# A vision transformer block on one core: one order of stages across tiles, units apart, tiles of 6, 6, 6, 4 groups

## The chip, the cores and the metric

The kernel runs on one core of a Trainium2 chip. A core has TensorE (PE in the rows, its weight loads are PEld), VectorE (DVE), ScalarE (ACT), GpSimd (POOL) and SyncE (SP), which here only issues DMAs. Each engine takes its own instructions strictly in the order in which they were written, and they meet through semaphores. TensorE reads SBUF and writes PSUM, which has eight banks; VectorE and ScalarE read PSUM back. TensorE runs at 1.2 or 2.4 GHz, whichever is granted. The metric is the device time of one execution in microseconds (us), as a median of several runs.

## The reference, cut to what matters

```python
def reference(x, cls_tok, ...):            # x: 64 images, 3 x 96 x 96, float32
    # tokens: image and four shifted copies, 16 x 16 patches, 36 a picture, 3840 features
    tn = (t - mu) * rsqrt(var + EPS) * ln_gamma + ln_beta
    h = concat(cls_tok, einsum("bnp,pd->bnd", tn, W) + b)            # 64 x 37 x 192
    # attention with one head of 192
    q, k, v = split(layernorm(h) @ W_attn)
    h = h + softmax(q @ k.T / sqrt(192)) @ v
    # block with a router
    n = ln(layernorm(h)); s = sigmoid(n @ Wr + br)
    # 6 of 37 tokens with the lowest score: attention with 12 heads; the others: a mix with the pooled tokens
    attn_out = mha(n)[selected] @ Wo + bo
    mix_out = (n + s * pooled(s, n)) @ Wm + bm
    h2 = layernorm(h) + where(selected, attn_out, mix_out)
    return h + h2 + gelu(ln(h2) @ W1 + bf1) @ W2 + bf2               # 64 x 37 x 192
```

Everything is float32. The whole forward pass is computed on the core; the host only rearranges inputs.

## The kernel before, in words

**Tiling.** Three images of 37 tokens make a *group* of 111 tokens, which lie on 111 partitions. The 64 images are 22 groups, the last of which to be counted holds one image. Groups are put into two *units* (0 and 1), up to three groups each, and both units together are a *tile*. There are four tiles, `TILES` (line 33): 2+2 groups in the first, 3+3 in the other three. All stages of one unit work in buffers of that unit, and in three PSUM banks of that unit (`bank(u, k)`). Two more banks, `spare(n)`, are taken in turn by the stages that belong to no chain of a unit: `patch`, `up` and `down`.

**Stages of a unit.** For each tile and unit, one after another, each being a few instructions on several engines:
- `squares` (ScalarE, line 448) and `patch` (TensorE, line 886, 8 matmuls of a group; ScalarE copies the result out) read the pixels, then `sums` and `token` (VectorE, lines 590 to 630, with a power on GpSimd, line 379) make the tokens `h`.
- `norm1` (VectorE, line 615) normalises, `flip1` transposes on TensorE (line 875), `uv`, `score`, `weigh`, `attend` are the first attention.
- `norm2`, `flip2`, `project`, `router`, `rank`, `pool`, `pick`, `query`, `logits`, `shares`, `flip3`, `context`, `out`, `scatter` are the routed part, and `norm3` (line 615 again, from `hid`) with `flip4` (line 875, copied out at line 784) ends the unit's chain.
- `up` (lines 1042 and 1043, six per unit, a GELU on ScalarE at line 533) and `down` (line 1054, one per group, added by VectorE at line 791 and sent out by SyncE at line 344) are the feed-forward part. They depend only on the end of the unit's chain and may run much later.

**What sets the order.** It is written out by hand as lists of names. `turns` (line 234) walks through them on every engine and calls that engine's part of the stage, so one list is the order of all five engines. There is one list per tile (a *turn*). A turn holds the whole chain of both units of its tile. Between them stand `up` and `down` of the tile before, and `next_squares` and `next_patch` of the tile behind; the last turn also has the feed-forward part of its own tile (`last_up`, `last_down`). In each list unit 1 follows unit 0 by a stage or two, and a turn ends with `flip4.1`, and the next one begins with `sums.0`.

**Loading.** SyncE's list is apart from this (lines 292 to 349). It first issues all weights and tile 0's pixels, `x_col` for the matmuls and `x_row` for the squares. Then, per tile, it waits until a unit's patches and squares are done and loads the next tile's pixels for that unit into the same buffers; then it sends the outputs of the tile before. `rows` (line 866) folds two scales and offsets into the weights `wz` and `w1`, once, in the first turn.

## Time and profile before

| | |
|---|---|
| median of 3 runs | 423.47 us (422.48 to 424.69) |
| the profiled execution, its own time | 420.79 us |
| its span in the profile | 419.0 us |
| TensorE busy | 367.8 us, 88% of the span |
| VectorE busy | 214.8 us, 51% |
| ScalarE busy | 174.4 us, 42% |
| GpSimd busy | 71.9 us, 17% |
| granted clock of TensorE, mean | 0.95 of full speed |
| DMA | 27.61 MB |

The share of busy time says which engine is the scarce one, and not where it waits. The span is the time from the first instruction to the last; the profiled execution's own time is 1.8 us longer. "PEclk" is the clock granted to TensorE as a share of 2.4 GHz, averaged over a stretch: 1.00 is 2.4 GHz throughout, 0.50 is 1.2 GHz throughout.

### The profile page before, as it was taken

The page shows a single profiled execution, that of the slowest core. Times are in us where ns is not written, and L with a number is a line of the kernel's source. Part 1 is how long each engine was busy: PE and PEld are TensorE (multiplying, and loading weights), DVE is VectorE, ACT ScalarE, POOL GpSimd, SP SyncE. Part 2 cuts the span into 40 slices and gives each one's busy share as a digit, 9 for nine tenths or more (in the row PEclk, how much of TensorE's full clock was granted, in tenths as well). Part 3 has the DMA queues.
Part 4 walks back from the last instruction along what each step waited for, and adds up shares of the span by engine and source line. Part 5 has one row for each costly group of instructions (what it writes and reads, how often), then busy time and mean ns, then how long its engine had stood idle before and what let it go on. Part 6 is the DMA issues. An engine that isn't in the chain of part 4 may idle for free.

```text
span 419.0 us, 6557 instructions
## 1 busy us (share of the span) xinstructions
PE 367.8 (88%) x2024; PEld 302.6 (72%) x2024; DVE 214.8 (51%) x779; ACT 174.4 (42%) x570; POOL 71.9 (17%) x81
## 2 busy tenths in 40 slices
PE   3997989997689899998969899999969879989996
PEld 2996667786567667897747577899837646878686
DVE  3524755465661436487473346467566255767301
ACT  2143126453326845342324866342333835550420
POOL 3001100130320112130320110140221020421200
PEclk9899889999659799999989999999999989999999
...
GB/s 185 241 245 227 225 223 100 2 195 78 219 1 2 0 2 2 0 19 187 156 160 3 0 0 2 0 11 33 10 0 2 0 1 1 2 25 10 18 8 41
DMA packets 9852, 27.61 MB, mean 66 GB/s; under 512 B 681, under 2 KB 5201, under 8 KB 9099
## 3 DMA queue, kind: packets, MB, share of 16 engines
...
q8 instruction: 16, 0.26, 0.3%
q14 instruction: 17, 0.14, 0.1%
...
## 4 chain that ended last, share of the span: by engine, by line
PE 66%; issue 7%; DVE 7%; ACT 6%; SPq 5%; DMA 4%; POOL 3%; DVEq 0%; ACTq 0%; POOLq 0%
PE ps L886 11%; PE ps L1054 9%; PE ps L1042 5%; DMA wz<-in_wz_dram 4%; PE ps L875 4%; PE ps L1043 4%; PE ps L900 4%; SPq L302 3%; PE ps L942 3%; PE ps L941 3%; PE ps L908 2%; PE ps L921 2%; PE ps L963 2%; PE ps L1029 2%; PE ps L1014 2%
## 5 line engine op out<-in xcount | busy, mean ns | idle before, releaser
L886 PE MATMUL ps<-w_eff,x_col 120*111 120x193 f32 x320 | 56.7, 331 | 1.3 <-DMA x_col<-in_x_col_dram 1.3
L886 PEld LDWEIGHTS ps<-w_eff,x_col 120*111 120x111 f32 x320 | 53.0, 178 | 1.9 <-DMA x_col<-in_x_col_dram 1.6
L1054 PE MATMUL ps<-w,late 128*111 128x192 f32 x264 | 45.2, 327 | 0.1
L1042 PE MATMUL ps<-z2T,w 97*128 97x333 f32 (+1 forms) x96 | 38.7, 489 | 6.3 <-ACT late L533 6.3
L1054 PEld LDWEIGHTS ps<-w,late 128*111 128x111 f32 x264 | 42.4, 176 | 0.6 <-issue 0.2
L1043 PE MATMUL ps<-z2T,w 96*128 96x333 f32 (+1 forms) x96 | 36.9, 469 | 0.0
L875 PE MATMUL ps<-cst,e 111*96 111x111 f32 x132 | 22.0, 282 | 15.5 <-DVE e L615 14.8
L448 ACT ACTIVATE x_row<-x_row 111x588 f32<-111x588 f32 (+1 forms) x88 | 34.0, 392 | 2.5 <-DMA x_row<-in_x_row_dram 2.5
L875 PEld LDWEIGHTS ps<-cst,e 111*96 111x96 f32 x132 | 15.0, 135 | 24.4 <-DVE e L615 20.0
L533 ACT ACTIVATE late<-ps 128x333 f32<-128x333 f32 (+1 forms) x48 | 19.7, 424 | 31.1 <-PE ps L1043 30.9
L1042 PEld LDWEIGHTS ps<-z2T,w 97*128 97x128 f32 x96 | 19.2, 219 | 13.6 <-ACT late L533 10.4
L379 POOL TENSOR_TENSOR sc<-sc,cst 111x3 f32<-111x3 f32 (+1 forms) x16 | 13.1, 816 | 84.7 <-DVE sc L611 73.2
L1043 PEld LDWEIGHTS ps<-z2T,w 96*128 96x128 f32 x96 | 21.4, 223 | 7.9 <-issue 1.3
L391 POOL TENSOR_TENSOR sc<-sc,cst 111x6 f32<-111x6 f32 (+1 forms) x8 | 10.0, 1245 | 90.7 <-DVE sc L611 90.7
L431 ACT ACTIVATE raw<-ps 111x193 f32<-111x193 f32 x22 | 7.3, 332 | 41.2 <-PE ps L886 33.8
L826 PE MATMUL ps<-late,gb 120*111 120x192 f32 x72 | 16.0, 377 | 8.1 <-DMA late<-in_w_tok_dram 5.3
L397 POOL TENSOR_TENSOR tmp<-tmp,late 111x576 f32<-111x576 f32 (+1 forms) x8 | 9.7, 1211 | 72.2 <-DVE tmp L715 72.2
L615 DVE TENSOR_SCALAR e<-h,mv,sc 111x192 f32<-111x192 f32 x44 | 14.2, 376 | 14.7 <-POOL sc L391 8.0
L900 PE MATMUL ps<-eT,w_qk 96*96 96x333 f32 (+1 forms) x64 | 20.5, 471 | 0.4 <-issue 0.4
L826 PEld LDWEIGHTS ps<-late,gb 120*111 120x111 f32 x72 | 14.1, 208 | 8.5 <-issue 8.4
L791 DVE TENSOR_TENSOR base<-ps,base 111x192 f32<-111x192 f32 x22 | 7.6, 351 | 24.1 <-PE ps L1054 19.2
L511 ACT ACTIVATE probs<-ps,lsc 108x111 f32<-108x111 f32 x44 | 14.9, 367 | 11.9 <-DVE lsc L735 11.9
...
## 6 DMA issues: line engine op xcount, KB each, us to landing
x_row<-in_x_row_dram SPq DMA_DIRECT2D x6, 1260.0 KB, 13.2
x_col<-in_x_col_dram SPq DMA_DIRECT2D x6, 1248.8 KB, 9.1
...
x_row<-in_x_row_dram SPq DMA_DIRECT2D x2, 840.0 KB, 22.8
x_col<-in_x_col_dram SPq DMA_DIRECT2D x2, 832.5 KB, 17.1
...
```

The lines of the kernel that those rows point to most:

```text
L379: g.tensor_tensor(dst[:, 0:n], src[:, 0:n], half[:, 0:n], ALU.pow).then_inc(s[ready], US)
L448: a_.activation(part, part, ACT.Square, scale=n ** 0.5, accum_out=sq[u][:, g, c:c + 1])\
L511: a_.activation(pr[u][:, k, :], bank(u, c)[0:HS, g * GT:(g + 1) * GT], ACT.Exp, bias=lsc[u][:, 1, k:k + 1], scale=DH ** -0.5, accum_out=ls ...
L533: a_.activation(gelu_t[u][:, m, 0:t.tok(u)], spare(m)[:, 0:t.tok(u)], ACT.Gelu).then_inc(s["gelu_done"], UP)
L615: v.tensor_scalar(e[u][:, g, :], src[u][:, g, :], mv[u][:, g, 0:1], sc[u][:, r, g:g + 1], ALU.subtract, ALU.mult).then_inc(s[name], t.gs(u ...
L826: norms = t.matmul(bank(0, 1)[0:GT, 0:D], beta[j][k].broadcast_to((KP, GT)), w_slot[j][k], start=(j == 0 and k == 0), stop=(j == CH - 1))
L875: last = t.transpose(bank(u, banks[c])[0:DH2, g * GT:(g + 1) * GT], src[u][:, g, c * DH2:(c + 1) * DH2], ident[0:GT, 0:GT])
L886: last = t.matmul(spare(k)[0:GT, 0:WCOL], x_col[u][:, j, g * GT:(g + 1) * GT], w_eff[:, j, :], start=(j == 0), stop=(j == CH - 1))
L900: last = t.matmul(bank(u, 2 - 2 * m)[0:DH2, 0:tile.tok(u)], w_qk[:, c, m * DH2:(m + 1) * DH2], eT[u][0:DH2, c, 0:tile.tok(u)], start=(c == ...
L1042: t.matmul(o, w1[:, 0, m * 128:(m + 1) * 128], z2T[u][:, 0, 0:tile.tok(u)], start=True, stop=False)
L1043: t.matmul(o, w1[0:DH2, 1, m * 128:(m + 1) * 128], z2T[u][0:DH2, 1, 0:tile.tok(u)], start=False, stop=True)\
L1054: last = t.matmul(spare(k)[0:GT, 0:D], gelu_t[u][:, m, g * GT:(g + 1) * GT], w2[:, m, :], start=(m == 0), stop=(m == FC - 1))
```

## The change

It does four things.
1. Tiles have 6, 6, 6 and 4 groups. The group with one image is now in the last tile.
2. The lists are new. There is a prologue and then one list per tile, but a list is no longer closed. The chain of a tile runs on into the next list: `prev_` names a stage of the tile before, `old_` one of the tile before that, `next_` one of the tile behind. `up` and `down` are now such stages as well, so `turns` no longer has its special cases.
3. What the new order would otherwise overwrite is given its own place: the statistics `bn` and `mv` have three slots per unit, one for each of the three normalisations.
4. `qk` and `rows`, once in the first turn, use the two spare banks.

The instructions, their number and their shapes are the same per group; each engine has the same stages to do. ScalarE's list has 24 loads of an activation table where it had 22, since GELU and exponential now alternate in other places.

```diff
-TILES = [[2, 2], [3, 3], [3, 3], [3, 3]]
+TILES = [[3, 3], [3, 3], [3, 3], [2, 2]]
...
-TURN = """
-    sums.0 up.0 token.0 up.1 up.2 norm1.0 sums.1 up.3 flip1.0 up.4 token.1 up.5 uv.0 norm1.1 up.6 flip1.1 score.0 up.7 uv.1
...
+TURN_2 = """
+    sums.0 patch.3 prev_logits.1 old_down.2 prev_flip3.0 prev_shares.1 old_down.3 prev_context.0 patch.4 token.0
+    prev_out.0 prev_flip3.1 prev_scatter.0 old_down.4 prev_norm3.0 prev_context.1 patch.5 sums.1 prev_flip4.0 old_down.5
...
+ORDERS = [PROLOGUE, TURN_0, TURN_1, TURN_2, TURN_3]
...
-        bn = per_unit("bn", [GT, GROUPS, 6])
-        mv = per_unit("mv", [GT, GROUPS, 2])
+        bn = per_unit("bn", [GT, 3, GROUPS, 6])
+        mv = per_unit("mv", [GT, 3, GROUPS, 2])
...
+            steps = {"old": -2, "prev": -1, "next": 1, "after": 2}
+            for n, order in enumerate(ORDERS):
+                for name, k in items(order):
+                    tile = max(0, n - 1)
+                    when, _, rest = name.partition("_")
+                    if when in steps:
+                        name, tile = rest, tile + steps[when]
                     t = Tile(eng, tile)
...
-                    first[i, u, g] = a, (1 if (i, u, g) == (0, 1, 1) else GI)
+                    first[i, u, g] = a, (1 if (i, u, g) == (NT - 1, 1, 1) else GI)
...
-            def normalise(t, u, src, r, name):
+            def normalise(t, u, no, src, r, name):
                 for g in range(t.n(u)):
-                    v.tensor_scalar(e[u][:, g, :], src[u][:, g, :], mv[u][:, g, 0:1], sc[u][:, r, g:g + 1],
+                    v.tensor_scalar(e[u][:, g, :], src[u][:, g, :], mv[u][:, no, g, 0:1], sc[u][:, r, g:g + 1],
...
             def qk(tile, _):
                 pe.wait_ge(s["d_attn"], 16)
+                spare_free(0, "qk_ev", 1)
...
-                if n >= 2:
-                    pe.wait_ge(s["rows_ev"], n - 1)
                 src, k, lo, hi = ROW_PARTS[n]
+                spare_free(n, "rows_ev", n + 1)
```

**Place one: VectorE where turn 1 meets turn 2, unit 0.** `hid0` and `e0` are unit 0's; `mom0`, `raw0`, `h0` belong to the tokens of the next tile. Lines of the changed kernel are four or five higher. Before, from `e1` of `norm3.1` to `norm1.0`:

```order
L615 TENSOR_SCALAR e1<-hid1,mv1,sc1 111x192 x3
L784 COPY z2T1<-ps 96x333
L590 TENSOR_REDUCE mom0<-sq0 111x3
...
L599 TENSOR_SCALAR mom0<-mom0 111x3
L621 SCALAR_TENSOR_TENSOR mom0<-mom0 111x3
L626 SCALAR_TENSOR_TENSOR tmp0<-colsum,mom0,tok_bias 111x192 x3
L630 SCALAR_TENSOR_TENSOR h0<-raw0,mom0,tmp0 111x192 x3
L605 BN_STATS bn0<-h0 111x6 x3
L608 BN_AGGR mv0<-bn0 111x2 x3
L611 TENSOR_SCALAR sc0<-mv0 111x3
L615 TENSOR_SCALAR e0<-h0,mv0,sc0 111x192 x3
```

The same tokens in the changed kernel, from `token.0` to `norm1.0`:

```order
L631 SCALAR_TENSOR_TENSOR tmp0<-colsum,mom0,tok_bias 111x192 x3
L635 SCALAR_TENSOR_TENSOR h0<-raw0,mom0,tmp0 111x192 x3
...
L756 COPY prT1<-ps 111x324
L780 TENSOR_TENSOR hid0<-hid0,ps 111x192 x3
...
L620 TENSOR_SCALAR e0<-hid0,mv0,sc0 111x192 x3
L762 TENSOR_TENSOR probs1<-ps,cst 96x648
L768 TENSOR_REDUCE ctxT1<-probs1 96x108
...
L789 COPY z2T0<-ps 96x333
L796 TENSOR_TENSOR base_0_1<-ps,base_0_1 111x192
L620 TENSOR_SCALAR e0<-h0,mv0,sc0 111x192 x3
```

The next tile's tokens of unit 0 were made behind the last copy of the tile before; now they are made before `scatter.0` (line 780) of the tile before, and only `norm1.0` is left behind `flip4.0`.

**Place two: TensorE at the same seam.** L875 (now L880) are the transposes of `flip4` and `flip1`, L1042 with L1043 (L1047 with L1048) one `up`, L886 (L891) patches, L1054 (L1059) a `down`. Before, from the last patches to `uv.0`, the `up`s that repeat left out:

```order
L886 MATMUL ps<-w_eff,x_col1 111x193 x16
L875 MATMUL ps<-cst,e0 96x111 x6
L875 MATMUL ps<-cst,e1 96x111 x6
L1042 MATMUL ps<-z2T0,w1 128x333
L1043 MATMUL ps<-z2T0,w1 128x333
...
L900 MATMUL ps<-eT0,w_qk 96x333 x4
```

Changed, from `flip3.1` of the tile before:

```order
L1010 MATMUL ps<-cst,probs1 111x108 x6
L1034 MATMUL ps<-ao0,pickT0 111x192 x3
L1059 MATMUL ps<-w2,late 111x192 x6
L1019 MATMUL ps<-prT1,late 96x108 x6
L891 MATMUL ps<-w_eff,x_col1 111x193 x8
L880 MATMUL ps<-cst,e0 96x111 x6
...
L1027 MATMUL ps<-wo,ctxT1 72x192
L1028 MATMUL ps<-wo,ctxT1 72x192
L1047 MATMUL ps<-z2T0,w1 128x333
L1048 MATMUL ps<-z2T0,w1 128x333
...
L905 MATMUL ps<-eT0,w_qk 96x333 x4
```

Both `flip4` used to stand together with only `up`s behind them. Now unit 0 has ended its chain while unit 1 is still at `context`, and patches and `down`s of two tiles back stand between the steps.

**Place three: ScalarE in the routed part of turn 1.** L533 (L537) is the GELU of an `up`, L490 (L494) the exponential of `project`. Changed:

```order
L537 ACT_TABLE_LOAD
L537 ACTIVATE late<-ps 128x333
L435 ACTIVATE late<-ps 111x386 x3
L494 ACT_TABLE_LOAD
L494 ACTIVATE sc0<-late 111x3
```

Before, this exponential had one table load before it in a turn, for unit 0; now a GELU has moved between the units, and each has one.

## Rows read from the trace of the kernel before

**Rows 1.** Ten stretches of the span: us, busy of each engine, clock, DMA share, GB/s.

```profile
0.00:30.00 30.00, 21.89 (x114) 21.43 (x115) 11.56 (x28) 8.12 (x25) 3.41 (x17) 0.94 0.96 224
30.00:60.00 30.00, 24.47 (x112) 18.36 (x111) 16.49 (x58) 8.02 (x32) 3.84 (x5) 0.89 1.01 229
60.00:100.00 40.00, 35.96 (x235) 31.14 (x234) 21.87 (x81) 20.72 (x90) 6.66 (x7) 1.00 0.44 105
100.00:150.00 50.00, 41.84 (x187) 34.55 (x186) 23.11 (x90) 23.01 (x70) 8.10 (x9) 0.76 0.22 52
150.00:200.00 50.00, 47.32 (x297) 39.92 (x296) 31.24 (x113) 21.59 (x80) 9.86 (x8) 1.00 0.22 49
200.00:250.00 50.00, 43.36 (x209) 32.01 (x208) 22.75 (x94) 26.82 (x81) 9.03 (x9) 0.97 0.26 62
250.00:300.00 50.00, 49.10 (x320) 43.52 (x319) 30.92 (x110) 19.08 (x71) 9.68 (x9) 1.00 0.04 12
300.00:340.00 40.00, 31.55 (x158) 22.88 (x157) 18.64 (x74) 20.60 (x52) 7.89 (x8) 0.99 0.00 1
340.00:393.00 53.00, 49.75 (x293) 39.99 (x293) 35.56 (x128) 21.64 (x60) 12.06 (x11) 0.97 0.04 11
393.00:419.00 26.00, 22.52 (x115) 18.82 (x113) 2.64 (x7) 4.82 (x11) 1.35 (x1) 0.98 0.07 20
```

**Rows 2.** Timeline of the start, TensorE and ScalarE: start us, us, engine, what, [idle before].

```profile
30.74 0.49 PE L844 MATMUL ps<-w_eff,gb 120*111 120x192 f32 x2
32.49 5.50 PE L886 MATMUL ps<-w_eff,x_col 120*111 120x193 f32 x32 [1.26 <-DMA x_col<-in_x_col_dram]
41.25 4.29 PE L866 MATMUL ps<-wz,cst 96*97 96x386 f32 x8 [1.87 <-DMA wz<-in_wz_dram]
...
24.61 0.69 ACT L448 ACTIVATE x_row<-x_row 111x588 f32<-111x588 f32 x1 [2.46 <-DMA x_row<-in_x_row_dram]
```

**Rows 3.** Page, DMA issues: pixels of a unit, KB each.

```profile
x_row<-in_x_row_dram SPq DMA_DIRECT2D x6, 1260.0 KB, 13.2
x_col<-in_x_col_dram SPq DMA_DIRECT2D x6, 1248.8 KB, 9.1
...
x_row<-in_x_row_dram SPq DMA_DIRECT2D x2, 840.0 KB, 22.8
x_col<-in_x_col_dram SPq DMA_DIRECT2D x2, 832.5 KB, 17.1
```

**Rows 4.** Stretch while the weights stream in.

```profile
14.00:31.00 17.00, 17.00 (x103) 16.87 (x101) 8.30 (x20) 6.08 (x24) 0.00 (x0) 0.97 1.03 244
```

**Rows 5.** Timeline of the seam of turns 0 and 1.

```profile
104.61 0.55 PE L875 MATMUL ps<-cst,e 111*96 111x111 f32 x4
...
107.51 1.26 DVE L615 TENSOR_SCALAR e<-hid,mv,sc 111x192 f32<-111x192 f32 x2 [0.62 <-POOL sc L379]
108.54 1.14 PE L875 MATMUL ps<-cst,e 111*96 111x111 f32 x4 [3.38 <-DVE e L615]
...
117.01 0.96 DVE L615 TENSOR_SCALAR e<-h,mv,sc 111x192 f32<-111x192 f32 x3 [1.10 <-POOL sc L379]
117.44 1.62 PE L875 MATMUL ps<-cst,e 111*96 111x111 f32 x6 [1.14 <-DVE e L615]
```

**Rows 6.** Stretch from logits.1 of turn 1 to norm1.1 of turn 2.

```profile
181.00:224.00 43.00, 36.61 (x200) 29.90 (x199) 28.94 (x92) 15.79 (x59) 10.64 (x10) 0.96 0.55 125
```

**Rows 7.** A group on ScalarE: form, count, busy us, mean ns, idle before.

```profile
L533 ACT ACT_TABLE_LOAD x11 | 14.1, 1283 | 6.0 <-PE ps L1043 5.9
```

**Rows 8.** Timeline of TensorE at full clock: 32 patch records; 12 of a down.

```profile
175.81 2.12 PE L1054 MATMUL ps<-w,late 128*111 128x192 f32 x12
...
199.19 5.42 PE L886 MATMUL ps<-w_eff,x_col 120*111 120x193 f32 x32
```

**Rows 9.** SyncE's queue behind the first outputs.

```profile
178.40 10.78 SPq L344 DMA_DIRECT2D out_dram<-base  x4
189.22 0.34 SPq L298 DMA_DIRECT2D x_col<-in_x_col_dram  x1
```

More of the change, by code:

```diff
@@ L69 @@
 NGB = 2 * CH * SH + CH + 1
-PROLOGUE = "attn.0 start.0 squares.0 squares.1 patch.0 patch.1 bias.0"
-FIRST_TURN = """
-    sums.0 patch.2 token.0 squares.2 patch.3 squares.3 qk.0 rows.0 norm1.0 sums.1 rows.1 flip1.0 token.1 rows.2
-    uv.0 score.0 norm1.1 rows.3 weigh.0 flip1.1 attend.0 uv.1 score.1 next_squares.0 next_patch.0 norm2.0 weigh.1 flip2.0
-    attend.1 project.0 norm2.1 router.0 rank.0 flip2.1 next_squares.1 next_patch.1 pool.0 project.1 pick.0 router.1 rank.1
-    query.0 next_squares.2 next_patch.2 pool.1 pick.1 logits.0 query.1 logits.1 shares.0 next_squares.3 next_patch.3
-    shares.1 flip3.0 next_patch.4 flip3.1 context.0 next_squares.4 context.1 out.0 scatter.0 next_patch.5 out.1 norm3.0
-    scatter.1 next_squares.5 flip4.0 norm3.1 flip4.1
@@ new lines @@
+"""
+TURN_3 = """
+    sums.0 prev_flip3.1 prev_context.0 patch.2 token.0 prev_out.0 squares.3 prev_context.1 prev_scatter.0 patch.3
+    prev_norm3.0 prev_out.1 sums.1 old_down.3 prev_flip4.0 prev_scatter.1 norm1.0 prev_up.0 prev_up.1 prev_up.2 flip1.0
+    token.1 prev_up.3 prev_norm3.1 uv.0 prev_flip4.1 norm1.1 prev_up.4 prev_up.5 flip1.1 score.0 weigh.0 uv.1 old_down.4
+    score.1 attend.0 weigh.1 old_down.5 prev_up.6 norm2.0 prev_up.7 flip2.0 attend.1 prev_up.8 project.0 router.0 norm2.1
+    prev_down.0 flip2.1 pool.0 rank.0 project.1 router.1 pick.0 rank.1 prev_up.9 query.0 pick.1 logits.0 pool.1 query.1
+    prev_down.1 shares.0 logits.1 prev_down.2 flip3.0 prev_up.10 shares.1 context.0 flip3.1 prev_up.11 out.0 context.1
+    scatter.0 norm3.0 prev_down.3 out.1 prev_down.4 flip4.0 scatter.1 prev_down.5 up.0 up.1 up.2 norm3.1 up.3 flip4.1 up.4
+    up.5 up.6 up.7 up.8 up.9 up.10 up.11 down.0 down.1 down.2 down.3
@@ L577, in rows @@
                 dst, _, lo, hi = ROW_PARTS[n]
-                at_ = bank(1, 1 + n % 2)[DH2:DH2 + 1, 0:hi - lo]
+                at_ = spare(n)[DH2:DH2 + 1, 0:hi - lo]
                 v.tensor_tensor(dst[DH2:, 0, lo:hi], at_, dst[DH2:, 0, lo:hi], ALU.add).then_inc(s["rows_ev"], 1)
```

81 lines of the change are left out of this document (37 added, 44 removed).

## The prediction

> **What bounds the kernel now.** I read the page first: TensorE is busy 88% of the span and no other engine more than 51%. TensorE has to do the same matmuls afterwards, so what can be won is only what it loses now. I therefore cut the span into ten stretches and wrote beside each how long TensorE sits idle and how low its clock is [rows 1]. As a measure of loss I take (stretch minus PE busy) plus (1 minus PEclk) times the stretch. The second part is rough, since a low clock costs only while TensorE works. This gives
>
> - 0 to 30: 8.1 + 1.8 = 9.9 us (start of the DMAs, effective weights)
> - 30 to 60: 5.5 + 3.3 = 8.8 (head of turn 0)
> - 60 to 100: 4.0 + 0 = 4.0 (rest of turn 0)
> - 100 to 150: 8.2 + 12.0 = 20.2 (seam of turns 0 and 1, first attention)
> - 150 to 200: 2.7; 250 to 300: 0.9 (routed parts of turns 1 and 2)
> - 200 to 250: 6.6 + 1.5 = 8.1 (seam of turns 1 and 2, first attention)
> - 300 to 340: 8.4 + 0.4 = 8.8 (seam of turns 2 and 3, first attention)
> - 340 to 393: 3.3 + 1.6 = 4.9; 393 to 419: 3.5 + 0.5 = 4.0 (the end)
>
> Together 72.3 us; 419.0 - 72.3 leaves 346.7 us of work at full clock, which I hold fixed. Half of the loss, 37.1 us, lies in the three stretches that begin with a seam. The routed parts, where patches stand between the steps, lose almost nothing. So the bound is TensorE, and the loss is how badly it is covered at the seams.
>
> The timeline of the first seam shows why [rows 5]. `flip4.0` is issued at 104.61, `flip4.1` waits 3.38 us for `norm3.1` on VectorE, and VectorE begins `norm1.0` only at 117.01: 9.5 us after `norm3.1`, because the whole of `sums.0` and `token.0` and two trips to GpSimd stand between them. In these 12.8 us TensorE has transposes and, by the list, four narrow `up`s. The granted clock of the whole stretch from 100 to 150 is 0.76, so about half of it is at 1.2 GHz, after TensorE had become sparse [rows 1]. The seam of turns 1 and 2 has more `up` to put there and its clock stays at 0.97, so it loses less.
>
> **The change part by part.** The sum is made against the profiled execution, span 419.0, its own time 420.79.
>
> *Seams.* VectorE now makes the next tile's tokens before it ends the old tile's chain (place one), and TensorE has patches, `down`s and `up`s between the steps (place two). The 9.5 us between `norm3` and `norm1` shrink to a copy and one normalisation. What is late next? All the work of a seam on VectorE is still to be done: from `logits.1` to `norm1.1` it is busy 28.9 us in 43.0 [rows 6]. TensorE's list for the same stages now holds two patches, four `down`s, six `up`s, four sets of transposes, the two `flip3`, `context`, `out`, `scatter` and `uv.0`. A patch is 2.6 us (5.42 for 32 records, a patch being 16) and a `down` 2.0 [rows 8]; the rest by its columns at the same rate is an estimate of 19 us, so 32 us in all. VectorE's 28.9 just fit below it, but each of the powers on GpSimd leaves VectorE waiting about 1.1 us [rows 5], where nothing else of its list may pass. I take 4 us of loss per seam with the attention behind it. Bounds: 1 us (all is covered) and 8 us (as now).
>  - 200 to 250: 8.1 to 4.0, -4.1. 300 to 340: 8.8 to 4.0, -4.8; there the tile is the small one and both `old_down` and `prev_up` are at hand.
>  - 100 to 150: 20.2 to 7. The `up`s are full-width now, as the tile before has six groups, and two patches stand in front of them. I expect the clock to hold as it does in 200 to 250, which takes away most of the 12.0. I leave 3 us more than at the other seams because no `down` is ready before the first `up`s. -13.2; bounds -3 (the clock falls again) and -17.
>
> *Start.* Tile 0 has six groups, so four loads grow by 420.0, 420.0, 416.3 and 416.3 KB [rows 3], 1.71 MB together; at 244 GB/s [rows 4] that is 7.0 us for all four, 1.7 to 1.8 each. The first `x_col` stands ahead of the weights: the end of `start`, at 31.2 now [rows 2], moves to 33.0. One patch follows. The second `x_col` lands at 32.49 now, as the wait there shows [rows 2]; three of the four grown loads are up to it, +5.3, so 37.8. TensorE idles about 2.2 us and then has three patches until 45.7. Against now, that is 2.5 us late after two more patches of work. `wz` comes at 41.25 + 7.0 = 48.3, and `rows.0` now stands behind `uv.0` and `score.0`, later than that: the 1.87 us wait for it goes. Net +0.6 us. But six groups have to pass the head of turn 0 with only `rows`, and from `attend` on one patch, as cover, and there are 4 next patches instead of 6 in the rest of the turn. The head loses 8.8 us with four groups; I add 4 for six. Sum for the first three stretches +4.6; bounds -2 and +12. The longer latencies of bigger instructions are partly paid by TensorE's own being bigger.
>
> *Inside the turns.* `up`s have moved between `project` and `router`, and with them GELU beside an exponential (place three). ScalarE loads a table 24 times instead of 22. Each load is 1.28 us [rows 7], and it now sits in front of the exponential of the router, for which `rank` waits. 150 to 200 and 250 to 300 lose 3.6 now; I take 6.0, +2.4; bounds 0 and +8.
>
> The Trainium skill, "ScalarE: Activation LUTs", section "What ACT_TABLE_LOAD costs", says that a switch is about 1283 ns of load and about 1380 ns of drain, 2.66 us in all. The trace agrees on the 1283 ns, and has the drain nowhere as a row of its own. By the page two more switches are 5.3 us of ScalarE and by the row 2.6; on TensorE's path the sum would be some 3 us longer at most.
>
> *Queue of SyncE.* The pixels of the last tile are loaded behind all outputs of the first one, as now: the queue sat 10.8 us at the first outputs before that load could be issued [rows 9]. Those outputs now end early in turn 2, with `old_down.5`, and `next_squares.0` follows about five TensorE stages (some 7 us) later, while such a pair of loads takes 9 to 13 us [rows 3]. ScalarE will sit some 3 us there. `uv.0`, `flip4.1` and two `up`s keep TensorE busy meanwhile, so I put nothing; without this cover it is +3, which I keep within the +8 above.
>
> *The end.* After the last `flip4.1` fewer and narrower `up`s and four `down`s remain. They are TensorE's own work and move nothing in the loss: 4.9 and 4.0 to 4.5 and 3.8, -0.6.
>
> *The rest* (three slots of statistics, spare banks for `qk` and `rows`, the one-image group at the end) changes no instruction's size. The extra wait for a free spare bank in `rows` is on an eviction that was waited for before as well. Zero.
>
> Sum: -4.1 - 4.8 - 13.2 + 4.6 + 2.4 - 0.6 = -15.7. Span 403.3, the profiled execution 405.1. The median of the runs is 2.7 above the profiled execution before, and I take a part of that as its luck: forecast 406.
>
> **The rivals.**
>
> *The seams vanish altogether* (chance 0.20). For it: 250 to 300 loses 0.9 us with patches between the steps, and the new seams look like it. Against it: VectorE's 28.9 us under 32. The time: seams at 1, 1 and 3 us instead of 4, 4 and 7 is -10, and start and inside at +2 and 0 is -5: 391.
>
> *The change doesn't do what it says* (0.14): VectorE becomes the bound at a seam. Its 28.9 us and six trips to GpSimd of 1.1 us are 35.5 us against TensorE's 32; this costs 3.5 a seam, and each wait in order on one engine makes the next one late, so that seams end at 7 or 8 us as now, and only the clock of 100 to 150 is gained. -8 there, +5 at the start, +2 inside: 420.
>
> *Slower* (0.12). One mechanism: the head of turn 0 starves and falls to 1.2 GHz. Place: 33 to 80 us. TensorE idles for `x_col`, then does short bursts between the steps of six groups. In 100 to 150 the same pattern had a clock of 0.76 and cost 20.2 us; over a head with 30 us of work, at 1.2 GHz throughout, it costs 30 us and some 5 of waits instead of 8.8, so +26, and the seam behind it, which has no `down`s, goes on at the low clock (-3 instead of -13.2). 420.8 + 26 - 3 - 8.9 + 2 = 437; with half of the head at 1.2 GHz, +13, it is 424. I take 430. It decides from 10 us more in the head than now, about 19 us of loss there. Against it: the present head is granted 0.89 in spite of several waits.
>
> **How the numbers follow.** Forecast 0.54, the rivals 0.20, 0.14 and 0.12. A change of this kernel can be told from none from about 0.5%, so "faster" is below 421.4. All of the forecast and of the first rival and half of the second are faster: 0.54 + 0.20 + 0.07 = 0.81. Within: the other half of the second, 0.07. Slower: the third, 0.12. The range should reach past 391 only little and up to the second rival: 389 to 421.
>
> **What would show it.** In the profile of the changed kernel: the wait of TensorE for `e` before `flip4.1`, 3.38 us at the first seam now [rows 5], falls below 2. The clock in the 50 us behind the first seam is above 0.9. Patches of unit 1 start at about 38 us after a wait for `x_col`. VectorE waits for GpSimd as often as now, while TensorE works. Idle time of TensorE within the routed part grows a little, before `rank`. The prediction is wrong if the head of turn 0 shows a clock below 0.75, or if a wait of ScalarE for `x_row` shows up on TensorE's path in turn 2.

## The result and the profile after

The changed kernel takes 374.52 us as a median (374.06 to 375.83), the kernel before 422.98 us in the same comparison. The ratio is 0.886, with an interval of 0.882 to 0.890: 11.4% less time. Forecast were 406 us and a range of 389 to 421. The direction was right, the size was not: the change wins three times the 15.7 us of my sum. The profiled execution took 374.06 us, its span is 372.3. Of e1 to e5 below some executions were in a slower state of the chip, and what is worked out for e1, e2 and e5 goes by the others, while every median is of all runs.

The page of the changed kernel: the busy time of each engine with its share of the span, and, from the table of slices, TensorE's clock in tenths.

```profile
PE 346.9 (93%) x2024; PEld 291.1 (78%) x2024; DVE 218.3 (59%) x779; ACT 174.9 (47%) x572; POOL 72.5 (19%) x81
...
PEclk9699999999999999999999999999999999999999
```

After the first 20 us the clock never falls again. The stretches of the changed kernel, cut at about the same stages, with the same columns as [rows 1] (the row of the third seam reaches some 17 us further into the routed part than before, which can move at most its 0.6 us of loss between two places):

```profile
0.00:30.00 30.00, 19.04 (x92) 18.34 (x93) 11.65 (x28) 4.90 (x10) 3.40 (x17) 0.89 0.96 224
30.00:60.00 30.00, 27.74 (x159) 23.83 (x158) 14.86 (x54) 13.53 (x63) 3.43 (x4) 1.00 0.99 221
60.00:100.00 40.00, 39.83 (x240) 31.72 (x239) 25.73 (x108) 22.51 (x89) 7.58 (x6) 1.00 0.37 89
100.00:150.00 50.00, 46.48 (x271) 38.56 (x270) 33.78 (x111) 29.31 (x106) 12.07 (x11) 1.00 0.46 106
150.00:190.00 40.00, 39.51 (x240) 32.77 (x238) 22.24 (x94) 26.38 (x79) 8.57 (x7) 1.00 0.02 5
190.00:240.00 50.00, 46.88 (x266) 38.12 (x267) 34.26 (x116) 21.57 (x70) 9.98 (x10) 1.00 0.36 77
240.00:280.00 40.00, 39.79 (x258) 33.57 (x257) 27.37 (x97) 21.53 (x67) 9.67 (x8) 1.00 0.02 5
280.00:330.00 50.00, 49.37 (x275) 39.33 (x275) 30.12 (x123) 22.62 (x59) 11.31 (x12) 1.00 0.03 8
330.00:372.00 42.00, 38.30 (x237) 34.90 (x235) 18.27 (x54) 12.51 (x39) 6.50 (x7) 1.00 0.06 18
```

The measure of loss of the prediction, (stretch minus PE busy) plus (1 minus PEclk) times the stretch, gives for these rows, beside the same places before and the step of the forecast:

| place | before | after | moved | forecast | missed by |
|---|---|---|---|---|---|
| start and turn 0 (0 to 100) | 22.7 | 14.3 + 2.3 + 0.2 = 16.8 | -5.9 | +4.6 | 10.5 |
| the three seams | 20.2 + 8.1 + 8.8 = 37.1 | 3.5 + 3.1 + 0.6 = 7.2 | -29.9 | -22.1 | 7.8 |
| inside turns 1 and 2 | 3.6 | 0.5 + 0.2 = 0.7 | -2.9 | +2.4 | 5.3 |
| the end | 8.9 | 4.0 | -4.9 | -0.6 | 4.3 |
| "work at full clock" | 346.7 | 343.6 | -3.1 | 0 | 3.1 |

The last column adds up to 31.0, the whole miss (403.3 forecast, 372.3 measured).

What TensorE still waits for, from the waits of the changed kernel (us in total, times, longest):

```profile
PE ps L831 <- issue: 5.6, 1, 5.6
PE ps L831 <- DMA late<-in_w_tok_dram: 5.4, 1, 5.4
PE ps L891 <- DMA x_col<-in_x_col_dram: 1.5, 1, 1.5
PE ps L1027 <- DVE ctxT L768: 1.5, 2, 1.0
PE ps L926 <- ACT uT L435: 1.1, 1, 1.1
...
PE ps L880 <- DVE e L620: 0.5, 1, 0.5
```

Eleven of these microseconds are the first 15 us of the kernel, where the first weights arrive. A wait of 3.38 us for `e` stood at one `flip4.1` before [rows 5]; now all waits for `e` together are 0.5. The first seam, from the timeline of TensorE and then of VectorE (start us, us, engine, what, [idle before]):

```profile
116.99 1.23 PE L880 MATMUL ps<-cst,e 111*96 111x111 f32 x6
...
122.24 0.83 PE L1047 MATMUL ps<-z2T,w 97*128 97x333 f32 x2 [0.76 <-ACT late L537]
...
126.84 1.53 PE L880 MATMUL ps<-cst,e 111*96 111x111 f32 x12
...
116.56 0.96 DVE L620 TENSOR_SCALAR e<-hid,mv,sc 111x192 f32<-111x192 f32 x3
...
124.75 0.96 DVE L620 TENSOR_SCALAR e<-hid,mv,sc 111x192 f32<-111x192 f32 x3
125.63 2.04 DVE L620 TENSOR_SCALAR e<-h,mv,sc 111x192 f32<-111x192 f32 x3
```

The transposes of `flip4.0` are at 116.99; `norm3.1` is written from 124.75, 7.8 us later, which is slower than in the kernel before (2.9 us from `flip4.0` to `e` there, [rows 5]), because VectorE makes `token.1` in between. TensorE doesn't notice: six `up`s fill the time. And `norm1.0` follows at 125.63, 0.9 us behind `norm3.1` where it had been 9.5.

### The profile page after: what moved, and what is told of

It reads as the page before. It is cut to its first block and busy times, and to the rows that moved or that the text cites. A ratio compares the mean times of both kernels' runs of the same rounds, so it can differ in the third digit from the quotient of the medians.

```text
span 372.3 us, 6562 instructions
## 1 busy us (share of the span) xinstructions
PE 346.9 (93%) x2024; PEld 291.1 (78%) x2024; DVE 218.3 (59%) x779; ACT 174.9 (47%) x572; POOL 72.5 (19%) x81
## 5 line engine op out<-in xcount | busy, mean ns | idle before, releaser
L891 PE MATMUL ps<-w_eff,x_col 120*111 120x193 f32 x320 | 55.2, 327 | 1.5 <-DMA x_col<-in_x_col_dram 1.5
L891 PEld LDWEIGHTS ps<-w_eff,x_col 120*111 120x111 f32 x320 | 52.0, 175 | 2.0 <-DMA x_col<-in_x_col_dram 1.8
L1059 PE MATMUL ps<-w,late 128*111 128x192 f32 x264 | 46.4, 327 | 0.8 <-ACT late L537 0.8
L1059 PEld LDWEIGHTS ps<-w,late 128*111 128x111 f32 x264 | 42.5, 176 | 2.3 <-ACT late L537 1.3
L1047 PE MATMUL ps<-z2T,w 97*128 97x333 f32 (+1 forms) x96 | 33.4, 428 | 1.2 <-ACT late L537 0.8
L1048 PE MATMUL ps<-z2T,w 96*128 96x333 f32 (+1 forms) x96 | 32.6, 420 | 0.0
L537 ACT ACTIVATE late<-ps 128x333 f32<-128x333 f32 (+1 forms) x48 | 20.0, 426 | 24.4 <-PE ps L1048 24.2
L620 DVE TENSOR_SCALAR e<-h,mv,sc 111x192 f32<-111x192 f32 x44 | 17.3, 445 | 10.8 <-POOL sc L395 9.3
L831 PEld LDWEIGHTS ps<-late,gb 120*111 120x111 f32 x72 | 14.4, 212 | 11.6 <-issue 11.4
L1048 PEld LDWEIGHTS ps<-z2T,w 96*128 96x128 f32 x96 | 18.2, 190 | 6.6
L1047 PEld LDWEIGHTS ps<-z2T,w 97*128 97x128 f32 x96 | 16.1, 189 | 6.3 <-ACT late L537 1.6
L557 DVE SCALAR_TENSOR_TENSOR w_eff<-late,gb,w_eff 120x192 f32<-120x192 f32 x28 | 11.7, 419 | 15.7 <-ACT w_eff L435 14.8
L880 PE MATMUL ps<-cst,e 111*96 111x111 f32 x132 | 18.0, 260 | 1.0 <-DVE e L620 0.5
L880 PEld LDWEIGHTS ps<-cst,e 111*96 111x96 f32 x132 | 13.9, 126 | 6.1 <-issue 2.4
```

Of the source, the lines that this page charges most:

```text
L537: a_.activation(gelu_t[u][:, m, 0:t.tok(u)], spare(m)[:, 0:t.tok(u)], ACT.Gelu).then_inc(s["gelu_done"], UP)
L557: w = v.scalar_tensor_tensor(out=w_eff[:, j, 0:D], in0=w_slot[j][k], scalar=gamma[j][k], in1=w_eff[:, j, 0:D], op0=ALU.mult, op1=ALU.add)
L620: v.tensor_scalar(e[u][:, g, :], src[u][:, g, :], mv[u][:, no, g, 0:1], sc[u][:, r, g:g + 1], ALU.subtract, ALU.mult).then_inc(s[name], t. ...
L831: norms = t.matmul(bank(0, 1)[0:GT, 0:D], beta[j][k].broadcast_to((KP, GT)), w_slot[j][k], start=(j == 0 and k == 0), stop=(j == CH - 1))
L880: last = t.transpose(bank(u, banks[c])[0:DH2, g * GT:(g + 1) * GT], src[u][:, g, c * DH2:(c + 1) * DH2], ident[0:GT, 0:GT])
L891: last = t.matmul(spare(k)[0:GT, 0:WCOL], x_col[u][:, j, g * GT:(g + 1) * GT], w_eff[:, j, :], start=(j == 0), stop=(j == CH - 1))
```

## The experiments

Medians are of the kernel named; the kernel before, beside them, had 421 to 423 us. The changed kernel is 374.52, and "more" is against that. On the chip of e12 and e13 it took 375.20 (e14); against that their differences are 0.7 us smaller.

### The parts by themselves

**e1, the tiles alone.** The kernel before, its code and its lists.

```diff
-TILES = [[2, 2], [3, 3], [3, 3], [3, 3]]
+TILES = [[3, 3], [3, 3], [3, 3], [2, 2]]
```

> The old lists and code with tiles of 6, 6, 6, 4 groups; patches 4 and 5 and their squares of the first tile are added to the first list. Theory A (the new lists are what pays, because they put work of TensorE between the steps at every seam and in the head of turn 0): about as before, 415 to 425 us, with the clock of the 50 us behind the first seam higher than 0.76, since that seam's ups are full-width. Theory B (the sizes pay: six groups in the head give TensorE bigger pieces to hide VectorE's latencies, and the end is shorter): 395 to 405 us.

420.02 us (413.06 to 426.71), ratio 0.982 (0.967 to 0.996). That is 8 us, and by the interval anything from 2 to 14. The granted clock of 100 to 150 us is 0.90 in its trace, where it was 0.76 [rows 1].

**e2, the lists alone.** The changed kernel with the small tile first. The lists were fitted to it by leaving out the patches and `down`s that a small tile doesn't have, and putting them back in the last one, where `prev_flip3.1`, `prev_context.0` and a patch now also stand ahead of `sums.0`.

```diff
-TILES = [[3, 3], [3, 3], [3, 3], [2, 2]]
+TILES = [[2, 2], [3, 3], [3, 3], [3, 3]]
```

> The new lists and code with the old tiles of 4, 6, 6, 6 groups; patches and squares 4 and 5 of the last tile are added to the last list, and two downs at its end. Theory A: 378 to 388 us, most of the gain is kept. Theory B: 400 us or more, with the head of turn 0 losing 8 us or more and a loss in the last turn, since a six-group chain there has fewer downs beside it.

395.38 us (391.26 to 401.97), ratio 0.925 (0.914 to 0.936). The lists alone win 32 us, by the interval 27 to 36. Its three runs that count took 391.26, 393.09 and 395.38, so the tiles on top of the lists are worth about 19, where alone they won 8. The two intervals nearly allow that the parts simply add up, and the fitted list was not tuned, which makes 19 an upper bound. What is sure is that the lists carry the larger part.

**e3, the code without the new order.** The changed kernel's code (three slots of statistics, spare banks) with the tiles and the lists of the kernel before.

> The old lists and old tiles in the new code: three slots of statistics, spare banks for qk and rows. Both theories: 423 us within 1 us; the new places are only what the new order needs. If it is faster by more, the slots or the spare banks remove waits of their own.

422.28 us, ratio 0.999 (0.994 to 1.004). "The rest: zero" was right.

### The seam

**e4, the early tokens in the old order.** As e3, with the sums and tokens of the next tile moved ahead of the end of the chain.

```diff
-... out.1 norm3.0 scatter.1 next_patch.4 next_squares.5 next_patch.5 flip4.0 norm3.1 flip4.1
+... out.1 next_sums.0 norm3.0 scatter.1 next_token.0 next_patch.4 next_squares.5 next_patch.5 flip4.0 norm3.1 next_sums.1 next_token.1 flip4.1
```

> As the run before, but sums and token of the next tile stand ahead of the end of the old tile's chain, as the only change: VectorE's part of the new order at a seam, without new cover on TensorE. If what counts is VectorE's chain between norm3 and norm1 (my prediction's first step): 410 to 414 us, 3 to 4 us at each of three seams, the clock behind the first seam above 0.9. If cover on TensorE counts: 419 to 423 us, for norm3 and flip4 then come later by the time of a token stage.

424.10 us, ratio 0.997 (0.992 to 1.002): nothing, and the clock of 100 to 150 us is 0.80 and not above 0.9. The timeline of TensorE at its first seam says why:

```profile
102.72 0.55 PE L859 MATMUL ps<-cst,e 111*96 111x111 f32 x4
108.97 1.14 PE L859 MATMUL ps<-cst,e 111*96 111x111 f32 x4 [5.70 <-DVE e L599]
```

The wait ahead of `flip4.1` has grown from 3.38 [rows 5] to 5.70. VectorE's work has only been moved from behind it to ahead of it.

**e5, the reverse: the new order without the early tokens.** In turns 1 to 3 each `token.u` stands right before `norm1.u`.

```diff
-    prev_out.1 token.0 prev_norm3.0 sums.1 prev_flip4.0 prev_scatter.1 prev_up.0 prev_up.1 token.1 prev_up.2 prev_up.3
-    next_squares.1 prev_norm3.1 prev_up.4 prev_up.5 next_squares.2 norm1.0 prev_flip4.1 norm1.1 flip1.0 next_squares.3
+    prev_out.1 prev_norm3.0 sums.1 prev_flip4.0 prev_scatter.1 prev_up.0 prev_up.1 prev_up.2 prev_up.3
+    next_squares.1 prev_norm3.1 prev_up.4 prev_up.5 next_squares.2 token.0 norm1.0 prev_flip4.1 token.1 norm1.1 flip1.0 next_squares.3
```

> The changed kernel with token.0 and token.1 of each tile moved behind flip4.0 and flip4.1 of the tile before, right ahead of norm1.0 and norm1.1, as they stood before; TensorE's list is untouched. Theory A1 (what pays at a seam is the work that stands on TensorE; VectorE's order is second): 375 to 379 us. Theory A2 (the early tokens are what lets that work be used): each of three seams loses the length of a token stage, 3 to 4 us, and some clock: 385 us or more.

403.32 us (399.42 to 406.68). The two that count took 399.42 and 400.69, on average 25.5 more than with the early tokens. At the first seam, TensorE and then VectorE:

```profile
128.96 1.25 PE L861 MATMUL ps<-cst,e 111*96 111x111 f32 x6 [1.85 <-DVE e L601]
130.02 3.79 PE L1040 MATMUL ps<-w,late 128*111 128x192 f32 x12
136.09 3.99 PE L886 MATMUL ps<-eT,w_qk 96*96 96x333 f32 x8 [2.28 <-DVE eT L626]
...
127.52 1.96 DVE L601 TENSOR_SCALAR e<-h,mv,sc 111x192 f32<-111x192 f32 x3 [1.10 <-POOL sc L364]
...
134.58 0.96 DVE L601 TENSOR_SCALAR e<-h,mv,sc 111x192 f32<-111x192 f32 x3 [1.11 <-POOL sc L364]
```

Now the transposes of `flip1` are the ones that wait, and between the waits the matmuls run at half clock (`down` 3.79 us where it took 2.12, [rows 8]). So the early tokens are worth nothing in e4 and 25.5 us here.

**e6, the `down`s out of the seams.** `old_down`s of turns 2 and 3 moved to the end of the list before.

```diff
-    sums.0 patch.3 prev_logits.1 old_down.2 prev_flip3.0 prev_shares.1 old_down.3 prev_context.0 patch.4 token.0
+    sums.0 patch.3 prev_logits.1 prev_flip3.0 prev_shares.1 prev_context.0 patch.4 token.0
```

> The changed kernel with the downs of the tile before last (four in turn 2, three in turn 3) moved out of the seams to the end of the list before. Nothing else moves: the same work is done, but 8 us and 6 us of it no longer stand between the steps at two seams. Theory A1: those two seams lose 3 to 6 us each, 381 to 386 us. If order within VectorE is what matters: 375 to 377 us.

396.63 us (396.48 to 398.23), ratio 0.939 (0.933 to 0.944), 22.1 more, where I had expected 7 to 12. Waits that the `down`s had covered are open, on TensorE:

```profile
184.15 9.73 PE L1040 MATMUL ps<-w,late 128*111 128x192 f32 x48 [2.08 <-ACT raw L416]
...
202.31 2.47 PE L1000 MATMUL ps<-prT,late 111*96 111x108 f32 x12 [3.25 <-ACT prT L416]
```

The first row is also the `down`s themselves, four in one piece of 9.73 us ahead of the next steps of the chain. How much of the 22.1 us is this and how much the open waits was not told apart.

**e10, the `up`s out of the seam.** Those between `flip4.0` and `flip4.1` moved behind `flip4.1`; tokens, patches and `down`s stay.

```diff
-    prev_out.1 token.0 prev_norm3.0 sums.1 prev_flip4.0 prev_scatter.1 prev_up.0 prev_up.1 token.1 prev_up.2 prev_up.3
-    next_squares.1 prev_norm3.1 prev_up.4 prev_up.5 next_squares.2 norm1.0 prev_flip4.1 norm1.1 flip1.0 next_squares.3
+    prev_out.1 token.0 prev_norm3.0 sums.1 prev_flip4.0 prev_scatter.1 token.1
+    next_squares.1 prev_norm3.1 next_squares.2 norm1.0 prev_flip4.1 prev_up.0 ... prev_up.5 norm1.1 flip1.0 next_squares.3
```

> The changed kernel with the `up`s that stand between `flip4.0` and `flip4.1` of the finished tile moved behind `flip4.1` (six in turn 1, four each in turns 2 and 3); the patches, the `down`s and the early tokens of the next tile stay where they are. Only `norm3.1` is waited for by `flip4.1`, and its wait was 3.38 us in the kernel before. Theory A (the seam is cheap because steps of single units cover every wait of the chain, and each run of them that is moved away opens the wait behind it): TensorE waits 2 to 3.5 us ahead of each `flip4.1` and nothing is given back behind, since ScalarE's and VectorE's chain to `up` and `norm1` starts no earlier: +5 to +10 us, 380 to 385. Rival B (it is the early tokens and the patches that do it, the `up`s may stand anywhere in the seam): within 2 us of 374.5.

395.26 us (394.00 to 399.05), ratio 0.938 (0.931 to 0.945): 20.7 more, where I had put down 5 to 10. TensorE and VectorE at its first seam:

```profile
126.18 1.62 PE L861 MATMUL ps<-cst,e 111*96 111x111 f32 x6 [6.00 <-DVE e L601]
...
125.75 0.96 DVE L601 TENSOR_SCALAR e<-hid,mv,sc 111x192 f32<-111x192 f32 x3
```

I had taken the wait of the kernel before, 2 to 3.5 us. But with `token.1` ahead of `norm3.1` the wait without cover is 6.00, near the 5.70 of e4. All waits for `e` are 10.3 us here where they were 0.5, and the clock of the three seam rows is 0.90, 0.93 and 0.93 where it was 1.00. VectorE does the same work at nearly the same time (`norm3.1` is written from 124.75 in the changed kernel, from 125.75 here); whether it costs is decided by what TensorE's list holds meanwhile.

**e13, the first seam alone put back.** The chain of tile 0 ends in turn 0 again, and the tokens of tile 1 come behind it.

```diff
-    logits.1 next_squares.4 shares.0 next_patch.2 next_patch.3 shares.1 flip3.0
+    ... shares.1 flip3.0 flip3.1 context.0 next_patch.4 next_squares.5 context.1 out.0 scatter.0 next_patch.5 out.1 norm3.0 scatter.1 flip4.0 norm3.1 flip4.1
...
+    sums.0 prev_up.0 token.0 prev_up.1 prev_up.2 norm1.0 sums.1 prev_up.3 flip1.0 next_squares.0 token.1 ...
```

> The changed kernel with the first seam alone put back: the chain of tile 0 (`flip3.1` to `flip4.1`) ends in turn 0 with the last two patches of tile 1 between its steps, and turn 1 begins with the sums and tokens of tile 1 among four `up`s, as in the kernel before; the other two seams stay new. Predicted in my forecast for this seam: 13.2 us; the trace shows 16.7 between 100 and 150 us (20.2 before, 3.5 after). Theory A (the places add up, each seam with its own loss): +13 to +18 us, 387 to 393, waits for `e` at `flip4.1` and `flip1.0` near 110 to 125 us and a clock below 0.9 there. Rival B (part of the 20.2 us was the small tile and its narrow `up`s, not the order): +5 to +10, 380 to 385.

382.48 us (380.47 to 384.56): 8.0 more. Rival B has it. Its waits on TensorE and its stretch (columns as in [rows 1]):

```profile
121.54 1.61 PE L870 MATMUL ps<-cst,e 111*96 111x111 f32 x6 [3.95 <-DVE e L610]
...
131.04 1.23 PE L870 MATMUL ps<-cst,e 111*96 111x111 f32 x6 [1.25 <-DVE e L610]
...
100.00:150.00 50.00, 41.87 (x208) 32.66 (x207) 29.39 (x91) 22.95 (x87) 10.50 (x10) 0.86 0.45 105
```

The old seam on a tile of six groups, with full-width `up`s, costs 8.0 us of time. The 16.7 are by the measure of loss, so the two can't be set against each other as they are. By the same measure this row loses 8.1 + 7.0 = 15.1 us, 11.6 more than in the changed kernel, and 5.1 less than the 20.2 of the kernel before. So some 5 of the 16.7 came with the four groups ahead of the seam, which is one place where tiles and lists meet, and the other 11.6 by the measure are 8.0 in time.

### The clock

**e7, filler in the old seam.** The kernel before with 20 matmuls whose results nobody uses, between `flip4.0` and `flip4.1` of tile 0.

```diff
+                if tile.i == 0 and u == 1:
+                    pe.wait_ge(*evicted[0])
+                    for _ in range(20):
+                        t.matmul(spare(0)[0:GT, 0:WCOL], w_eff[:, 0, 0:GT], w_eff[:, 1, :], start=True, stop=True)
```

> The kernel before with 20 matmuls (40 records of 193 columns, about 6.5 us at 2.4 GHz) into a free spare bank ahead of flip4.1 of the first tile, where TensorE waited 3.38 us; their result is not used. It adds some 3 us of work behind that wait. If the low clock of 0.76 in the 50 us behind the first seam comes from TensorE having become sparse there, and costs 12 us as my sum had it: the clock rises above 0.9 and the time falls to 412 to 418 us in spite of the added work. If the clock is given by something else, or costs little since TensorE waits anyway: 424 to 427 us.

425.68 us, ratio 1.006 (1.002 to 1.010). The stretch that had a clock of 0.76 [rows 1]:

```profile
100.00:150.00 50.00, 41.43 (x214) 35.80 (x214) 22.10 (x87) 22.07 (x68) 8.09 (x9) 0.88 0.23 52
```

The clock rose to 0.88, by my measure 5.6 us less loss, and the time did not fall. The filler has a price of its own, which the timeline of TensorE tells apart from what the clock gave. In e7, and then the same `attend.1` in the kernel before:

```profile
106.87 0.55 PE L875 MATMUL ps<-cst,e 111*96 111x111 f32 x4
...
122.11 1.62 PE L875 MATMUL ps<-cst,e 111*96 111x111 f32 x6 [3.45 <-DVE e L615]
...
153.40 1.14 PE L929 MATMUL ps<-tmp,probs 111*111 111x192 f32 x6
```

```profile
149.76 1.14 PE L929 MATMUL ps<-tmp,probs 111*111 111x192 f32 x6
```

`flip4.0` was already 2.3 us later than before (104.61, [rows 5]) when the filler began. At `uv.0` it is 4.7 us (126.50 to 121.84), so the filler cost 2.4; at `attend.1` it is 3.6, and the whole span is 3.6 longer (422.6 to 419.0). So the better clock won back about 1 us, and not 5.6. What TensorE did faster it mostly waited for: 3.45 us ahead of `flip1.0`, where it had been 1.14. The chain through VectorE set the pace.

### The start and turn 0

**e8, a wait moved.** In the changed kernel the first patches' `x_col` is waited for ahead of the second offset matmuls, which start at 14.47 after 5.57 us of idling. The wait goes behind them.

```diff
-                        pe.wait_ge(s["d_x_col0"], 16)
...
+                    if j == 1:
+                        pe.wait_ge(s["d_x_col0"], 16)
```

> The changed kernel with the wait for the first x_col in start moved behind the second set of the offset matmuls (line 831), which do not need it. Seen in its trace: these stood still 5.57 us until 14.47, and then ran at half clock. Expected: start ends 2 to 4 us earlier, but the patches of unit 1 still wait for their x_col until about 39 us, so that most is handed to that wait: 373 to 375 us. If more is gained, the wait for x_col is not what binds the start.

375.68 us (374.45 to 377.06): no gain. TensorE, here and in the changed kernel:

```profile
38.93 3.37 PE L892 MATMUL ps<-w_eff,x_col 120*111 120x193 f32 x19 [1.49 <-DMA x_col<-in_x_col_dram]
```

```profile
34.77 2.85 PE L891 MATMUL ps<-w_eff,x_col 120*111 120x193 f32 x16
39.14 1.07 PE L891 MATMUL ps<-w_eff,x_col 120*111 120x193 f32 x5 [1.52 <-DMA x_col<-in_x_col_dram]
```

The start ended only 0.2 us earlier (34.59), where I had expected 2 to 4: the wait for `x_col` now ended at 14.37, and the matmuls behind it ran at half speed until 21 us, in the changed kernel until 19. The second `x_col` came at 39 us all the same, so up to there the DMAs set the time.

**e9, `rows` early.** In turn 0 only.

```diff
-    ... patch.4 squares.4 patch.5 flip1.0 qk.0 sums.1 token.1
-    squares.5 uv.0 score.0 norm1.1 rows.0 rows.1 weigh.0 ...
+    ... patch.4 squares.4 patch.5 qk.0 rows.0 rows.1 flip1.0 sums.1 token.1
+    squares.5 uv.0 score.0 norm1.1 weigh.0 ...
```

> The changed kernel with one thing of the old head put back: in the list of turn 0 `qk.0`, `rows.0` and `rows.1` stand ahead of `flip1.0`. `rows.0` needs `wz`, which in the trace before was there at 41.25 after a wait of 1.87 us, and in the changed kernel, where x of unit 1 is larger, `rows.0` ran at 55.29 without a wait. Theory A (the head of turn 0 is cheap because TensorE's list there never reaches a transfer before it has landed): TensorE waits for `wz` for 1 to 4 us between 44 and 50, and since `flip1.0` with all of the chain behind it is queued behind that wait, as much is lost for good: 377 to 381 us. Rival B (the head is cheap because of the patches of unit 1 alone, which cover whatever comes late): the time stays at 374.5, within 1.5 us. My predicted term of +4.6 us for the start would come back in part under A.

380.79 us (379.10 to 382.45), 6.3 more. The size is theory A's, the mechanism isn't: `wz` was there.

```profile
39.55 11.12 PE L887 MATMUL ps<-w_eff,x_col 120*111 120x193 f32 x48 [2.63 <-DMA x_col<-in_x_col_dram]
...
52.71 2.80 PE L867 MATMUL ps<-wz,cst 96*97 96x386 f32 x8 [0.74 <-DVE w_qk L572]
55.34 0.73 PE L876 MATMUL ps<-cst,e 111*96 111x111 f32 x6
57.92 2.79 PE L901 MATMUL ps<-eT,w_qk 96*96 96x333 f32 x7 [1.84 <-issue]
```

Part of it is that `flip1.0` stands behind `rows` and then has nothing behind itself to hide the copy of its result (1.84 at 57.92). The patches took 11.12 us instead of 8.13, the first of them at half clock, behind a wait of 2.63 us. That wait is 1.1 us longer than in the changed kernel: 0.7 because the start ended earlier (patches at 34.07, there 34.77), 0.4 because `x_col` came later. Neither follows from where `rows` stands, so the traced execution can't say how much of the 6.3 us is due to `rows`. The other runs say that it isn't the clock in the main: the two of e9 with a mean clock of 0.995 took 379.10 and 380.51 us, the two of the changed kernel with the same clock 374.75 and 375.83.

**e12, turn 0 in the old order.** The changed kernel, with the prologue and turn 0 up to `flip3.0` as before, for six groups.

```diff
-    sums.0 token.0 patch.1 patch.2 patch.3 norm1.0 squares.3 patch.4 squares.4 patch.5 flip1.0 qk.0 sums.1 token.1
+    sums.0 patch.3 token.0 squares.3 patch.4 squares.4 patch.5 squares.5 qk.0 rows.0 norm1.0 sums.1 rows.1 flip1.0 token.1 rows.2
...
```

> The changed kernel (tiles of 6, 6, 6, 4 groups, all later lists, the seams) with the old order of the stages before the first turn and in turn 0 up to `flip3.0`, with the two more patches that a tile of six groups has; the chain still goes over into turn 1 as in the changed kernel. Theory A (the order of turn 0 itself is worth the 10 us or more that my term for the start missed): TensorE waits again in 30 to 100 us as it did in the kernel before, +8 to +14 us, 382 to 389. Rival B (turn 0 gains because its end, with the transposes of `flip3` and `flip4`, has gone into turn 1, and its own order is worth little): 374.5 to 378.

385.44 us (382.39 to 387.87): 10.9 more, as theory A has it. TensorE there:

```profile
57.82 2.46 PE L901 MATMUL ps<-eT,w_qk 96*96 96x333 f32 x8 [1.37 <-issue]
67.20 1.20 PE L930 MATMUL ps<-tmp,probs 111*111 111x192 f32 x6 [1.94 <-ACT tmp L431]
...
106.49 1.49 PE L998 MATMUL ps<-uT,qblk 99*108 99x111 f32 x12 [1.47 <-DVE qblk L724]
```

In the changed kernel's timeline none of these three groups has a wait.

### A faster version

**e11, loads ahead of outputs.** In the changed kernel SyncE sends tile 0's outputs ahead of the last tile's loads. In this version the outputs follow.

```diff
-                for j in ([i - 1] if 0 < i < NT - 1 else [i - 1, i] if i == NT - 1 else []):
+                for j in ([0, 1] if i == 2 else [2, 3] if i == 3 else []):
```

> The changed kernel with the output transfers of tile 0 asked for after the loads of the last tile instead of ahead of them, on SyncE; nothing else moves. In the trace of the changed kernel ScalarE waits 15.8 us in all for x_row of a tile, five times, the longest 5.1 us, and one of those waits reaches TensorE as the 1.06 us ahead of `up` at 221.54 (uT late from ScalarE). Theory A (that wait comes from loads queued behind outputs): the long wait of ScalarE goes, TensorE wins the 1.06 us and at most 1 more: 373 to 374.3. Rival B (the loads come late because their buffers come free late, the outputs ahead of them are hidden): no change, within 0.5 us of 374.5, and ScalarE's wait stays near 5 us.

372.59 us (372.10 to 373.96), a little below what theory A gave. The two versions were then timed beside each other, as **e14** (the changed kernel again) and **e15** (this version again).

> The changed kernel itself, unaltered, as the measure for the next one on the same chip. Both theories: 374.5 us, within 1.

> The version in which the last tile's loads are asked for ahead of the outputs of tile 0, timed beside the changed kernel on one chip. Theory A (ScalarE's wait of 5.1 us for x_row, of which 1.06 reach TensorE, is what it saves): 1 to 2 us faster than the changed kernel run beside it. Rival B (the 1.9 us between the two earlier medians came from different calls): within 0.5 us of it.

375.20 us (373.11 to 378.27) and 372.93 us (372.21 to 373.85), six runs each. The means differ by 2.3 us, 0.6%, after 1.9 between e11 and the first runs of the changed kernel. The single runs overlap, so neither comparison would settle it alone; that both give about 2 us, and that the wait is gone from the trace, speaks for theory A. SyncE in the changed kernel, and in e15:

```profile
131.16 75.54 SPq L348 DMA_DIRECT2D out_dram<-base  x6
206.74 1.01 SPq L302 DMA_DIRECT2D x_col<-in_x_col_dram  x1
```

```profile
181.73 1.00 SPq L302 DMA_DIRECT2D x_col<-in_x_col_dram  x1
...
204.91 10.39 SPq L348 DMA_DIRECT2D out_dram<-base  x6
```

The loads of unit 0 are issued 25 us earlier, those of unit 1 by 5 (203.34 instead of 208.46). ScalarE's wait in the changed kernel, and TensorE's for the `uT` that came late behind it:

```profile
219.18 0.69 ACT L452 ACTIVATE x_row<-x_row 111x588 f32<-111x588 f32 x1 [5.09 <-DMA x_row<-in_x_row_dram]
221.54 1.42 PE L926 MATMUL ps<-uT,eT 96*111 96x111 f32 x12 [1.06 <-ACT uT L435]
```

In e15 the same squares begin at 214.43 without a wait, and TensorE's 1.1 us for `uT` is gone from its waits. This version is the fastest that was run.

## Why the prediction was wrong

Where it was right: TensorE is the bound and its work did not change; the loss lay at the seams and the new order takes it away there; the clock behind the first seam is 1.00 (above 0.9 was asked for); the wait of `flip4.1` is below 2. The second `x_col` came at 39.1 (37.8 forecast), the start ended at 34.8 (33.0), and the wait for `wz` vanished. The new code alone is worth nothing (e3). ScalarE has the 24 table loads.

1. **Start and turn 0, +4.6, measured -5.9.** The step that failed: "The head loses 8.8 us with four groups; I add 4 for six." I priced the longer chain of a tile of six groups and took the order of its stages as the same. It isn't. `flip1.0` stands ahead of `rows`, and `rows` and the patches of the next tile stand where TensorE had waited. From 30 to 100 us it loses 2.5 us where it lost 12.8. e12 measures this term alone: the old order of turn 0 costs 10.9 us. The first 30 us did get worse (14.3 after 9.9), by more than the 1.8 us that I gave the end of `start`, and e8 did not move them.

2. **Seams, -22.1, measured -29.9.** The step that failed: "VectorE's 28.9 just fit below it, but each of the powers on GpSimd leaves VectorE waiting about 1.1 us [rows 5], where nothing else of its list may pass. I take 4 us of loss per seam with the attention behind it." There is something else to pass: with `token.0` and `norm3.0` interleaved by hand, VectorE's list has another unit's work between a power's input and its use. At the first seam the timeline shows VectorE's `e` at 116.56, 124.75 and 125.63 without any wait for GpSimd, where e5, with the tokens late, shows 1.10 and 1.11. "VectorE waits for GpSimd as often as now" was a sign I had named, and it did not come: in the rows of the three seams these waits are 6 of together 5.9 us where they were 17 of 18.5. They are not gone, and the second seam still has three of them (3.4 us). My first rival, that the seams vanish, comes nearest, with 1, 1 and 3 us at the seams (second, third, first) where 3.1, 0.6 and 3.5 were measured. Its 391 was missed by the start, the inside and the end.

3. **The 13.2 us of the first seam** were nearly right in size (16.7 by the measure) and wrong in kind. I had put 12.0 of the 20.2 down to the clock as a cost of its own. e7 raised the clock there from 0.76 to 0.88 and won about 1 us by it, and e13 puts the old seam back behind a full tile for 8.0 us, with 4.6 us of idling more in 100 to 150 and a clock of 0.86. The low clock came with a chain that TensorE waits for. Where the waits come back, the clock's part does cost: in e10 the three seam rows lose 23 us more by the measure and the time is 20.7 more. But it is not to be had by itself. How the 5 us of the small tile divide between its narrow `up`s and its shorter steps was not tried by itself.

4. **Inside the turns, +2.4, measured -2.9.** The step that failed: "Each load is 1.28 us [rows 7], and it now sits in front of the exponential of the router, for which `rank` waits." The loads are there, 12 of them for the GELU now (11 before, [rows 7]) and 24 in all. They cost TensorE nothing: it has no wait at all from 150 to 190 us and one of 0.2 us from 240 to 280. That it is the `up`s and patches between the steps that cover them is read from the lists, and no run took them away. The profile groups of ScalarE in the changed kernel (form, count, busy, mean ns, idle before):

```profile
L537 ACT ACT_TABLE_LOAD x12 | 15.4, 1283 | 6.0 <-PE ps L1048 4.5 <-issue 1.3
```

5. **The end, -0.6, measured -4.9.** I said of the last turn's `up`s and `down`s that they "move nothing in the loss". The last 26 us do lose the same (22.62 us busy now, 22.52 before, [rows 1]). The gain lies ahead of them, in the routed part of the last turn, where units now stand apart with `prev_up`, `prev_down` and `old_down` between them. I had priced only the tail. No experiment took this by itself.

6. **Work, 3.1.** TensorE busy minus what my measure takes for the clock is 3.1 us less, with the same instructions. Both traces have the same 2024 matmul records by shape, and at full clock they come to some 330 us (an estimate from the spacing of the records of each shape), so the work is equal. The rest of 346.7 is short gaps and half-clock stretches that my measure counts as work, and a denser stream has fewer. This one is bookkeeping.

7. **Queue of SyncE, put at nothing, worth some 2 us.** The step that failed: "`uv.0`, `flip4.1` and two `up`s keep TensorE busy meanwhile, so I put nothing". ScalarE waited 5.1 us for `x_row` and not 3, and 1.06 of it reached TensorE at 221.54. So one of the signs that I had named for a wrong prediction, such a wait on TensorE's path in turn 2, did come. It lies within the 3.1 us of the second seam, and e15 against e14 prices it at 2.3 us (1.9 by e11).

One common error stands behind 1, 2, 4 and 5: I asked of each edit what it costs with the rest as before, and the lists are a single edit. The experiments give early tokens 0 us in the old lists and 25.5 in the new, `up`s in the seam 20.7, `down`s 22.1: together 68 us, more than the 48 us won by everything. A step that leaves its place opens its own wait and delays all that stands behind it in order, on every engine.

The slower rival (the head of turn 0 starves and falls to 1.2 GHz) did not come: the clock of 30 to 60 us is 1.00. In e9 it is 0.88 there, behind a wait of 2.63 us ahead of the patches, and even so the kernel took 380.79 us.
